# A wide-and-deep recommender on one core: first bias in a matmul row, hi and lo halves stacked for the all-ones sums, relu written back to PSUM

**Trace summary.** The page is one execution under the profiler, slowest core; times in us unless marked ns, Lnnn a source line. Parts: engine busy times, 40 slices in busy tenths (PEclk is TensorE's granted clock), DMA queues, the critical chain, the costliest instruction groups (busy, mean ns, idle before and its releaser), DMA issues.

```text
span 638.2 us, 8885 instructions
## 1 busy us (share of the span) xinstructions
PE 595.1 (93%) x3184; PEld 529.5 (83%) x3184; DVE 265.5 (42%) x600; ACT 272.6 (43%) x420; POOL 406.6 (64%) x423
## 2 busy tenths in 40 slices
PE   0197999999999999899999999999999999999998
PEld 0197899999999999799998888888887888888885
DVE  6447779443425342263154341352244343150223
ACT  6156656633745432173345231462435243261323
POOL 6777777777777777777777777777777774000000
DMA  7759599899999587777775677766675576555500
GB/s 258 251 152 352 163 383 369 301 338 333 332 311 318 166 288 236 220 224 248 248 239 159 187 220 213 234 218 216 221 222 158 169 235 209 188 193 197 197 34 0
DMA packets 83113, 146.78 MB, mean 230 GB/s; under 512 B 14667, under 2 KB 15445, under 8 KB 83070
## 3 DMA queue, kind: packets, MB, share of 16 engines
q1 hardware_dynamic: 69604, 132.52, 60.5%
q0 software_dynamic: 13312, 13.66, 9.8%
q10 hardware_dynamic: 154, 0.04, 0.0%
HBM read 133.05 MB, written 13.12 MB: 229 GB/s over the span
## 4 chain that ended last, share of the span: by engine, by line
PE 58%; POOL 31%; issue 10%; DMA 1%; DVE 0%; ACT 0%; DVEq 0%
POOL rows L283 31%; PE bank L619 17%; PE bank L621 17%; PE bank L620 17%; PE bank L633 1%; PE bank L632 1%; PE bank L638 1%; DMA rows<-emb,idx 1%; PE bank L652 1%; PE bank L636 0%; DMA par<-params 0%; PE bank L687 0%; DVE x_l L486 0%; ACT prob L401 0%; PE bank L750 0%
## 5 line engine op out<-in xcount | busy, mean ns | idle before, releaser
L283 POOL DMA_INDIRECT rows<-emb,idx x416 | 405.0, 973 | 128.2 <-issue 126.5
L297 ACT CAST w_h<-w_in 128x1024 fp32r<-128x1024 f32 x125 | 129.2, 1047 | 179.0 <-DMA w_in<-w 63.3
L619 PE MATMUL bank<-x_h,w_h 128*128 128x512 f32 (+3 forms) x520 | 182.1, 350 | 8.6 <-DVE x_l L486 8.6
L620 PE MATMUL bank<-x_l,w_h 128*128 128x512 f32 (+3 forms) x520 | 181.6, 349 | 0.0
L621 PE MATMUL bank<-x_h,w_l 128*128 128x512 f32 (+3 forms) x520 | 181.5, 349 | 0.0
L619 PEld LDWEIGHTS bank<-x_h,w_h 128*128 128x128 f32 x520 | 99.1, 191 | 19.4 <-DVE x_l L486 9.6
L619 PE MATMUL bank<-even_h,w_h 128*128 128x512 f32 (+3 forms) x310 | 108.0, 349 | 0.4 <-DVE w_l L451 0.3
L621 PE MATMUL bank<-even_h,w_l 128*128 128x512 f32 (+3 forms) x310 | 107.7, 348 | 0.0
L620 PE MATMUL bank<-even_l,w_h 128*128 128x512 f32 (+3 forms) x310 | 107.7, 347 | 0.0
L620 PEld LDWEIGHTS bank<-x_l,w_h 128*128 128x128 f32 x520 | 99.1, 191 | 9.7
L621 PEld LDWEIGHTS bank<-x_h,w_l 128*128 128x128 f32 x520 | 99.1, 190 | 9.6
(11 more groups left out here) (80 smaller groups left out, 487.1 us busy)
## 6 DMA issues: line engine op xcount, KB each, us to landing
w_l<-lo_kept SPq DMA_DIRECT2D x200, 256.0 KB, 3.5
w_in<-w0e SPq DMA_DIRECT2D x130, 256.0 KB, 4.9
w_in<-w SPq DMA_DIRECT2D x120, 256.0 KB, 4.3
lo_kept<-w_l SPq DMA_DIRECT2D x25, 512.0 KB, 6.2
rows<-emb,idx POOLq DMA_INDIRECT x416, 3.5
h_f<-w SPq DMA_DIRECT2D x1, 512.0 KB, 4.9
h_f<-w0n SPq DMA_DIRECT2D x1, 308.0 KB
num_in<-num_t SPq DMA_DIRECT2D x2, 90.0 KB, 3.6
```

The source lines that it names most:

```text
L283: pool.indirect_dma_start(rows[q][:, c, :], None, emb, bass.IndirectOffsetOnAxis(ap=idx[:, at:at + 1], axis=0)).then_inc(rows_here[q], 16)
L297: nc.scalar.copy(w_h[:, s, :], w_in[:, s, :]).then_inc(w_hi, 1)
L619: nc.tensor.matmul(dst, wh[:, cols], xh, start=False, stop=False, skip_group_check=shared)
L620: nc.tensor.matmul(dst, wh[:, cols], xl, start=False, stop=False, skip_group_check=shared)
```

**Old kernel.**

| what | value |
|---|---|
| median of 3 runs | 641.38 us (638.5 to 643.19) |
| profiled execution: its own time, its span | 639.97 us, 638.2 us |
| TensorE busy (weight loads) | 595.1 us, 93% (529.5 us) |
| VectorE, ScalarE busy | 265.5 us, 272.6 us |
| GpSimd busy | 406.6 us, 64% |
| granted TensorE clock | 1.00 over the whole span |
| TensorE idle, named by a releaser | 30.2 us before its first matmul, 8.6 us for `x_l` of L486 (4 times), 1.6 us for others |
| chain that ended last | PE 58%, POOL 31%, issue 10% |

**Reference program.**

```python
emb = emb_tables[table_ids, cat_features]                 # 26 x 2048 x 64
x = concatenate([numerical_features, emb_flat], axis=1)    # 2048 x (13 + 1664)
linear_out = relu(x @ w_wide + b_wide)
h = x
for w, b in ((w0, b0), (w1, b1), (w2, b2), (w3, b3)):      # 1024, 1024, 512, 256 wide
    h = relu(h @ w + b)
return sigmoid(h @ w4 + b4 + linear_out)
```

**Change tried.** The first layer's bias becomes a 14th row of the numerical weights, and the numerical input gets a row of ones (padded to 16 rows). With no bias left to add, ScalarE writes relu as the hi part straight from PSUM, and VectorE makes the lo part in one operation, max with 0 minus hi. For four sums of layer 1 and the four of layer 2 the relu is written back into PSUM in place of the buffer `h_f`. For the wide sum and the logit terms, the upper 64 partitions are copied down and added to the lower 64; the hi part of this stands in partitions 0 to 63 of `wide_hl` and the lo part in 64 to 127, so that one matmul with ones sums both. The last group of embeddings is put in its place by both engines, each for itself: ScalarE casts four quarters straight to `x_h`, VectorE copies them to `last_x`. In the last unit the wide sum is taken one step before the end of layer 2, its relu and split follow, and its two one-row matmuls move ahead of layer 3. The logit matmul of a unit moves behind the next unit's fifth sum. The first index computation covers the 8 columns of the first unit and not 64.

```diff
+        def in_place(layer, m):
+            return layer == 2 or layer == 1 and m >= HS
+
+        def relued(u, n, layer, m):
+            return sums(u, n, layer, m) if in_place(layer, m) else h_f[:, m, 0:n]
...
 # ScalarE
-                        last.then_inc(last_placed, 1)
-                        act.wait_ge(last_placed, u + 1)
...
-                    x = last_x[:, 0:n] if q == QF else turned[:, b, 0:n]
-                    nc.scalar.copy(x_h[:, q % XS, b, 0:n], x).then_inc(x_hi, 1)
+                    if q < QF:
+                        nc.scalar.copy(x_h[:, q % XS, b, 0:n], turned[:, b, 0:n]).then_inc(x_hi, 1)
+                    else:
+                        t6, x6 = placed(n, x_h[:, q % XS, 0, 0:n])
+                        for h in range(2):
+                            for g in range(2):
+                                last = nc.scalar.copy(x6[64 * g:64 * g + 64, :, h, :], t6[64 * h:64 * h + 64, g, :, :])
+                        last.then_inc(x_hi, 1)
...
+                if layer == 0:
+                    for m in range(count):
+                        act.wait_ge(summed, TILES * u + place(u, 0, m) + 1)
+                        if u == 0 and m // 2 % 2:
+                            act.wait_ge(h_split, m - 1)
+                        nc.scalar.activation(dst[:, m, 0:n], sums(u, n, 0, m), ACT.Relu).then_inc(h_hi, 1)
+                    return
...
+            def fold(u, n, done, of):
+                wait(act, half_added, done)
+                nc.scalar.copy(upper[:, 0:n], of).then_inc(upper_here, 1)
...
+                act.wait_ge(half_added, done + 1)
+                nc.scalar.copy(wide_hl[0:P // 2, 0:n], folded[:, 0:n]).then_inc(half_hi, 1)
...
-                    nc.scalar.copy(wide_h[:, 0:n], h_f[:, 0, 0:n]).then_inc(terms_hi, 1)
+                    fold(u, n, 2 * u + 1, h_f[P // 2:, 0, 0:n])
...
 # VectorE
+            def fold(n, done, lower, ready):
+                dve.wait_ge(upper_here, done + 1)
+                wait(dve, half_hi, done)
+                nc.vector.tensor_tensor(folded[:, 0:n], lower, upper[:, 0:n], ALU.add).then_inc(half_added, 1)
+                dve.wait_ge(half_added, done + 1)
+                dve.wait_ge(half_hi, done + 1)
+                nc.vector.tensor_tensor(wide_hl[P // 2:, 0:n], folded[:, 0:n], raw(wide_hl[0:P // 2, 0:n]), ALU.subtract).then_inc(ready, 1)
...
+                if layer == 0:
+                    for m in range(len(banks[layer])):
+                        dve.wait_ge(h_hi, HALVED * u + m + 1)
+                        nc.vector.scalar_tensor_tensor(lo[:, m, 0:n], sums(u, n, 0, m), 0.0, raw(hi[:, m, 0:n]),
+                                                       ALU.max, ALU.subtract).then_inc(h_split, 1)
+                    return
...
-            row_numbers(0, slice(0, C0), (0,))
+            first = UNITS[0] // BLK
+            row_numbers(0, slice(0, first), [(0, slice(0, first))])
...
 # TensorE
+            def linear(u, n):
+                pe.wait_ge(wide_split, u + 1)
+                pe.wait_ge(h_split, HALVED * u + FIRST[1] + 7)
+                nc.tensor.matmul(home(u, LINEAR)[0:1, 0:n], ones[:], wide_hl[:, 0:n], start=True, stop=True).then_inc(linear_done, 1)
+
+            def last_linear(u, n):
+                pe.wait_ge(h_split, HALVED * u + FIRST[1] + 8)
+                pe.wait_ge(linear_split, 1)
+                nc.tensor.matmul(LAST_LOGIT[0:1, 0:n], ones[0:1, :], relu_h[:, 0:n], start=True, stop=False)
+                nc.tensor.matmul(LAST_LOGIT[0:1, 0:n], ones[0:1, :], relu_l[:, 0:n], start=False, stop=False)
...
+                    wait_relu(pe, u - 1, TILES - 2)
                     for m in fifth(u):
                         numerical(u, n, m)
                     input_tile(u, n, 0, fifth(u))
+                    wait_relu(pe, u - 1, TILES - 1)
+                    pe.wait_ge(terms_split, u)
+                    n0 = UNITS[u - 1]
+                    nc.tensor.matmul(home(u - 1, LOGIT)[0:1, 0:n0], ones[:], wide_hl[:, 0:n0], start=True, stop=True).then_inc(logits_done, 1)
...
+                    if k == M1 - 2 and not n_next:
+                        linear(u, n)
+
+                if n_next:
+                    linear(u, n)
+                else:
+                    last_linear(u, n)
...
 # host
-        "num_t": stacked(np.asarray(r_numerical_features).T, 2), ...
+        "num_t": stacked(np.asarray(r_numerical_features).T, np.ones((1, BATCH), np.float32), 2), ...
-        "w0n": stacked(w0[:NUM], 3), ...
+        "w0n": stacked(w0[:NUM], np.asarray(L0_rec_b0).reshape(1, -1), 3), ...
```

More of the change, by code:

```diff
@@ L14 @@
 NUM = 13
+ROWS = 16
 UNITS = [256, 320, 448, 512, 512]
@@ L106, in build @@
         x_l = sb("x_l", [P, XS, 2, UNIT], F32R)
-        num_in = sb("num_in", [BLK + NUM, UNIT])
+        num_in = sb("num_in", [BLK + ROWS, UNIT])
         num_x = sb("num_x", [P, UNIT], F32R)
@@ L110, in build @@
         wide = sb("wide", [P, UNIT])
-        wide_h = sb("wide_h", [P, UNIT], F32R)
-        wide_l = sb("wide_l", [P, UNIT], F32R)
+        upper = sb("upper", [P // 2, UNIT])
+        folded = sb("folded", [P // 2, UNIT])
+        wide_hl = sb("wide_hl", [P, UNIT], F32R)
+        relu_h = sb("relu_h", [1, UNIT], F32R)
+        relu_l = sb("relu_l", [1, UNIT], F32R)
         w_in = sb("w_in", [P, WS, D0])
@@ L184, in wait_relu, with placed @@
         def wait_relu(eng, u, t):
-            eng.wait_ge(relu_done[t % 2], TILES // 2 * u + t // 2 + 1)
+            eng.wait_ge(relu_done[t % 2], (TILES - M0) // 2 * u + (t - M0) // 2 + 1)
         def wait_slot(eng, u, t, m):
[L190 to L195, removed]
+            eng.wait_ge(h_split, HALVED * u + t - m)
+            if FIRST[1] <= t < FIRST[1] + M3:
+                wait(eng, terms_split, u)
         def copied(kt, half):
             return bank[4 + kt % 2 * 2 + half]
+        def placed(n, x):
+            return (turned[:, 0, 0:n].rearrange("p (b c i) -> p b c i", b=2, i=BLK),
+                    x.rearrange("p (c h i) -> p c h i", h=2, i=BLK))
         def raw(ap):
             return ap.bitcast(F32)
-        wn_in = h_f[0:2 * BLK + NUM, 0:2, :].rearrange("p s n -> p (s n)")
+        wn_in = h_f[0:2 * BLK + ROWS, 0:2, :].rearrange("p s n -> p (s n)")
         w3_in = h_f[:, 2:4, :].rearrange("p s n -> p (s n)").rearrange("p (k n) -> p k n", k=M2)
@@ L320, in split_x @@
                         wait_used(act, u - 1, ST1 - 1)
-                    x = last_x[:, 0:n] if q == QF else turned[:, b, 0:n]
-                    nc.scalar.copy(x_h[:, q % XS, b, 0:n], x).then_inc(x_hi, 1)
+                    if q < QF:
[6 more added lines that the diff above has]
+                        last.then_inc(x_hi, 1)
             def split_num(u, n):
                 act.wait_ge(num_here, 16 * (u + 1))
-                nc.scalar.copy(num_x[0:BLK + NUM, 0:n], num_in[:, 0:n]).then_inc(num_hi, 1)
+                nc.scalar.copy(num_x[0:BLK + ROWS, 0:n], num_in[:, 0:n]).then_inc(num_hi, 1)
             def evacuate(u, n, layer):
@@ L334, in relu @@
                     act.wait_ge(summed, TILES * u + t0 + place(u, layer, m) + 1)
-                    wait_slot(act, u, t0 + m, m)
-                    nc.scalar.activation(h_f[:, m % HS, 0:n], sums(u, n, layer, m), ACT.Relu,
+                    if not in_place(layer, m):
+                        wait_slot(act, u, t0 + m, m)
+                    nc.scalar.activation(relued(u, n, layer, m), sums(u, n, layer, m), ACT.Relu,
                                          bias=par[:, t0 + m:t0 + m + 1]).then_inc(relu_done[0], 1)
+                if layer == 0:
[5 more added lines that the diff above has]
+                    return
                 def hi(m):
                     wait_relu(act, u, t0 + m)
-                    nc.scalar.copy(dst[:, m, 0:n], h_f[:, m % HS, 0:n]).then_inc(h_hi, 1)
+                    nc.scalar.copy(dst[:, m, 0:n], relued(u, n, layer, m)).then_inc(h_hi, 1)
                 relu(0)
@@ L350, in evacuate, with relu_wide @@
                     hi(m + 1)
+            def fold(u, n, done, of):
+                wait(act, half_added, done)
+                nc.scalar.copy(upper[:, 0:n], of).then_inc(upper_here, 1)
+                if done % 2:
+                    act.wait_ge(linear_done, u + 1)
+                else:
+                    wait(act, logits_done, u)
+                act.wait_ge(half_added, done + 1)
+                nc.scalar.copy(wide_hl[0:P // 2, 0:n], folded[:, 0:n]).then_inc(half_hi, 1)
+            def relu_wide(u, n):
+                act.wait_ge(linear_done, u + 1)
+                wait(act, logits_read, u)
+                nc.scalar.activation(relu_w[:, 0:n], home(u, LINEAR)[0:1, 0:n], ACT.Relu,
+                                     bias=par[0:1, COL_BW:COL_BW + 1]).then_inc(wide_relu, 1)
             def start_unit(u, n):
@@ L366, in unit @@
                 act.wait_ge(wide_added, ADDS * (u + 1))
-                wait(act, logits_done, u)
```

(79 more changed lines are left out.)

13 lines of the change are left out of this document (6 added, 7 removed).

**Effect.** Faster: a run takes 0.5% less time than it did.

The changed kernel takes 637.34 us (median of 13 runs, 636.76 to 640.79) where the kernel before takes 641.38 us (13 runs, 638.50 to 645.21): a ratio of 0.995, interval 0.9933 to 0.9968, so 3.2 us less by the ratio (2.1 to 4.3 by its interval). Measured a second time on another occasion it gave 636.97 against 639.97 us, ratio 0.9954 (0.9931 to 0.9978). The profiled execution after took 636.87 us, with a span of 635.1 us beside 638.2 us before, the clock at 1.00 in both.

A forecast was written before the change was run, and what follows sets the result against it. Gathers were taken to bound the kernel until 266 us, TensorE behind that. Terms: 1.1 us from matmuls plus 0.2 from the gathers, 1.3 us less than 641.38, so 640.1 us; range 637.3 to 642.6.

The forecast's parts named there:

- What bounds the kernel: Whole kernel: until 266 us it goes at the pace of the gathers, behind that at TensorE's.
- Only an earlier start of the gathers helps ahead of 266 us: First index computation: 8 columns per operation and not 64, so all gathers come an estimated 0.1 to 0.2 us sooner.
- ScalarE and VectorE, relieved by the relus in PSUM: Behind 266 us: relus in PSUM and shorter chains relieve two engines that hold nobody up there; no gain counted.
- Five matmuls behind the resume: Wide sums of units 2, 3, 4 and logit sums of units 2, 3: one all-ones matmul less each, 1.1 us.
- The last unit: Kernel's end: two one-row matmuls leave TensorE's wait for relu; 0.46 us paid, 0.3 to 0.4 gained, about nothing.
- The four matmuls ahead of 266 us: Units 0 and 1: four of the nine removed matmuls, lost in waiting for gathers, so no gain.
- The logit sum's longer chain: Before a logit sum: folding adds two steps, ending near 494.0; matmul at about 494.55, some 0.5 us to spare.
- The strongest way to the slower side: Unit starts: folding hops 0.3 us longer each or ScalarE late; TensorE waits a microsecond per unit, giving 643.5 us.

**Why the direction was right and the size too small.**

The forecast was 640.1 us, 1.3 us less than before, with 1.1 us from five matmuls and 0.1 to 0.2 from the gathers. The measured gain is 3.2 us (ratio 0.995), in a second measurement 0.9954. The main cause is the step that I had all but left out: the gathers are issued sooner, because the change takes away VectorE operations that read both operands from SBUF, and those lengthen the issue of the gathers beside them. With the relus and their subtractions put back into SBUF and all else of the change kept, the ratio was 0.9998. The 637.34 us lie at the very edge of the stated range, 637.3 to 642.6, which came from the spread of three runs and not from the mechanism; that they are inside is luck. Part of the forecast's level is chance too: it started from 641.38 us, and in three later rounds the kernel before took 639.9 to 640.0.

**What bounds the kernel: right.** The kernel was said to go at the gathers' pace until about 266 us, where TensorE waits for rows of unit 2, and at TensorE's behind. Leaving out two of 416 gathers (2.5 us of issue) made the kernel before 2.1 us faster (ratio 0.9967), with no matmul less.

**Only an earlier start of the gathers helps ahead of 266 us, and it is worth 0.1 to 0.2 us: the step that failed.** I took the issue of gathers as a constant pace and looked only at its start. The start didn't move (first gather at 3.93 us before, 3.98 after). The pace did: the gather that TensorE waits for near 263 us is issued at 258.58 us and not at 260.04. A gather's issue takes 0.94 us, but 1.15 to 1.26 us in many places where VectorE reads two operands from SBUF. Ten traces of this kernel and its variants hold 4,154 gathers. 646 of them took over 1 us, and every one of these had a VectorE operation with two SBUF operands beside it, as 1,685 gathers in all had. Of the 2,469 others none took over 1 us: not the 1,596 beside an idle VectorE, the 295 beside a transpose alone, or the 284 beside operations with one operand in PSUM and one in SBUF alone. The change rewrites just such subtractions to read PSUM. Over the 83 gathers ahead of the one that TensorE waits for, the four kernels with the subtractions in SBUF need 106.2 to 106.8 us and the four with them in PSUM 104.1 to 105.1. The trace before had it in plain view: gathers of 1.16 to 1.26 us in the chain of waits, where the others take 0.94.

The Trainium skill, page "GPSIMD Engine Reference", section "1. Specifications", says that GpSimd's SBUF interfaces are shared with VectorE, with contention against VectorE instructions with two SBUF inputs, among others. The trace agrees: 646 slow gathers beside such operations, none without. The page "SBUF — State Buffer" of the Trainium skill, section "SBUF: two separate sides", calls the shared ports an exclusive lock that whichever starts first holds for its whole instruction, where the loser fully blocks; two SBUF inputs count only against a GpSimd operation that reads SBUF. In the trace a gather doesn't wait for all of VectorE's work: beside eight back-to-back subtractions of 4.24 us in all, 0.49 us each, three gathers took 1.22, 0.94 and 1.15 us (the third runs on beside the folding add, which also reads SBUF twice). The 0.2 to 0.3 us that two of them lost are less than one subtraction, which would fit a wait for the rest of one; no run here shows what decides which gathers lose.

With the relus put back through SBUF and all else of the change kept, that gather went out at 259.85 us and the ratio was 0.9998. With the relus in PSUM alone it went out at 258.61 us. With 32 useless two-operand subtractions added to the changed kernel it went out at 259.44 us and a wait of 1.9 us came back; with 32 transposes instead, at 258.14 us and no wait, though that kernel was no faster (0.9969 against 0.9976). Two gathers fewer in the changed kernel gave 0.9951, nothing measurable beyond the change itself; with the relus put back through SBUF, two gathers fewer brought 0.9998 to 0.9953.

**ScalarE and VectorE, relieved by the relus in PSUM, hold nobody up behind 266 us: true, and the wrong place to look.** TensorE didn't wait for them there. What the change in VectorE's operands was worth came ahead of 266 us, on a third engine, GpSimd.

**Five matmuls behind the resume, 1.1 us: 0.8 us measured.** From TensorE's resume to the end 371.76 us became 370.94; with the relus through SBUF and the matmuls still gone it was 370.95, with the relus in PSUM and the matmuls kept 371.75. The term was over-sized in the last unit. The four matmuls gone from units 2 and 3 gave 0.97 us (forecast 0.86). The last unit was to give the 0.23 us of its wide sum and lose nothing by the two one-row matmuls that move out of the gap at the end; it took 0.15 us back, as TensorE lost 0.51 us in the stream and won 0.36 at the end. The four matmuls ahead of 266 us were said to be lost in waiting for gathers; nothing measured contradicts it.

**The logit sum's longer chain, said to have half a microsecond to spare: right, 0.4 us were left.** In unit 3 the terms were ready at 488.24 us, the folded pair at 491.17 us, and the matmul stood at its place at 491.55; TensorE didn't wait. The strongest way to the slower side, a wait at every unit's start, didn't come.

**The landing: 0.8 us, not forecast.** In the profiled pair the gather that TensorE waits for landed in 3.51 us after and 4.32 before. It goes with where that gather falls in the weight stream, which issues four loads of 256 KB in a burst. The burst next to it, before (gather issued at 260.04 us) and after (at 258.58):

```profile
258.42 0.80 SPq L244 DMA_DIRECT2D w_l<-lo_kept  x2
259.27 0.90 SPq L234 DMA_DIRECT2D w_in<-w  x2
```

```profile
259.15 0.80 SPq L259 DMA_DIRECT2D w_l<-lo_kept  x2
260.00 0.91 SPq L249 DMA_DIRECT2D w_in<-w  x2
```

In the five traces where a burst began 0.4 to 1.8 us ahead of the gather, it landed in 4.2 to 4.9 us; in the four where the burst began behind it, in 3.3 to 3.5 us; in the tenth, with the burst 2.6 us ahead, in 4.1. The changed kernel is in either group: 3.51 and 3.39 us as it is, 4.86 with two gathers fewer. That is read from traces, without a run of its own. So the 0.8 us in the profiled pair may be chance; nothing shows them to be the change's.

What stays open: the parts add up in the traces (0.8 us of matmuls, 1.5 of issue, 0.8 of landing), but not in the ratios. The relus in PSUM alone gave 0.9992 (0.9975 to 1.0008), the rest alone 0.9998 (0.9982 to 1.0014), together 0.995. The two alone add up to 0.1% where 0.5% was measured together; the intervals are just wide enough to hide that, and an effect that only the two together have was not ruled out. I can't say how the 3.2 us divide to better than 1 us.

**What to carry to other kernels.**

A queue of gathers that GpSimd issues without a pause sets a pace that VectorE can slow: read the duration of single issues, not their mean, and look at what VectorE reads while one is long. Moving one operand of a VectorE operation from SBUF to PSUM can pay though VectorE itself gets no faster (265.5 us busy before, 265.7 after) and isn't on the path. Where TensorE waits for a gather, ask of every change in VectorE's work what it does to the issues ahead of that wait, not to what stands behind it.

**What the runs showed of the hardware.**

- A gather of 128 rows takes 0.94 us to issue, and the next starts 0.30 us later. Beside VectorE operations with two SBUF operands, 646 of 1,685 gathers took 1.0 to 1.57 us; without one beside them, none of 2,469 took over 1 us.
- A matmul of 448 columns has two paces at the same granted clock of 1.00. In the kernel before, unit 2's matmuls start every 202.7 ns; in the profiled run of the changed one every 206.7 ns from 222 to 264 us, then every 202.7. In the kernel with 32 transposes the 206.7 ns lasted from 222 us to the end of unit 2, some 600 matmuls, so 2.4 us (600 x 4 ns). With 256, 320 and 512 columns the pace was 120.0, 146.7 and 226.7 ns in the stretches compared. Five of ten traces had the slower pace in unit 2: five of the seven of the changed kernel and its variants, none of the three of the kernel before and its variants. What sets it wasn't tried. Where it lasted to the unit's end, with the transposes and with the relus through SBUF and two gathers fewer, the profiled executions took 639.38 and 640.46 us beside medians of 638.53 and 637.92.
